# A feed-forward, linear attention, feed-forward layer: narrow products regrouped by tile form, v placed through DRAM, first and last steps written out

## The diff under test

- q, state growth and scores are written in tiles of 32 columns (128x32, and 64x32 for scores) where they were in 128x64 and 64x128; attend stays in 128x32 and 64x32. In the body's new order q is followed by state growth, and attend by the scores of the next step. Attend's wait is split.
- q, scores, state growth, k and v, the output's transposes and its product change PSUM banks.
- v goes to DRAM in two transfers and from there into vbd in four, where sixteen transfers went from tile to tile; the three masked copies of v, before three transfers, are made by ScalarE.
- Each engine has a new body order, and its own list for the first eight (`fill`) and the last (`drain`) iterations. The first eight inputs are loaded without waiting for buffers.

```diff
-        psQ = bank_B0.rearrange("q (g t) -> q g t", g=G)
-        psKV = bank_B1[:, 0:4 * KV].rearrange("q (p n) -> q p n", p=2)
+        psQ = bank_A0.rearrange("q (g t) -> q g t", g=G)
+        psKV = bank_B0[:, 0:4 * KV].rearrange("q (p n) -> q p n", p=2)
         psKT = bank_B1[:, 0:P]
-        psS = bank_B1[:, 0:NC * VW]
+        psS = bank_A1[:, 0:NC * VW]
-        psOT = by_half(bank_A1)
-        psW = bank_A1.rearrange("q (p d) -> q p d", p=2)
+        psOT = by_half(bank_B1)
+        psW = bank_B0.rearrange("q (p d) -> q p d", p=2)
...
+        def run(eng, fill, body, drain):
+            fill()
+            with eng.Fori(FIRST // 2, STEPS // 2) as m:
+                for u in range(2):
+                    def stage(work, lag, *args):
+                        work(m * 2 + u - lag, (u - lag) % 2, *args)
+                    body(stage)
+            drain()
...
             def place_v(k, q):
-                for n in range(NC):
-                    for j in range(J):
-                        sp_eng.dma_start(vbd[j * C:(j + 1) * C, q, :, n, j, 0:HD],
-                                         vaug[n * C:(n + 1) * C, q, :, NC - 1, j, 0:HD], ...
+                sp_eng.wait_ge(A["vaug"], upto(k))
+                for p in range(2):
+                    sp_eng.dma_start(v_scratch[q][:, p].rearrange("s n d -> n s d"),
+                                     vaug[:, q, p, NC - 1].rearrange("q j d -> q (j d)"), ...
+                sp_eng.wait_ge(v_out[q], 32 * (k // 2 + 1))
+                for j in range(J):
+                    sp_eng.dma_start(vbd[j * C:(j + 1) * C, q, :, :, j, 0:HD],
+                                     v_scratch[q].rearrange("s p n (j d) -> j s p n d", j=J)[j][:, :, :, 0:HD], ...
...
             def q_product(k, q, left, d):
                 for g in range(G):
                     for ci in range(CI):
                         for p in range(2):
-                            last = mm(psQ[p * KV:(p + 1) * KV, g, :], wkvq[:, ci, (2 + g) * KV:(3 + g) * KV],
-                                      h2T[:, ci, p, :], start=ci == 0, stop=ci == CI - 1, skip_group_check=True)
+                            for r in range(0, KV, C):
+                                o, w = p * KV + r, (2 + g) * KV + r
+                                last = mm(psQ[o:o + C, g, :], wkvq[:, ci, w:w + C], h2T[:, ci, p, :],
+                                          start=ci == 0, stop=ci == CI - 1, skip_group_check=True, tile_position=(0, o))
...
             def state_growth(k, q, left, d):
                 for p in range(2):
-                    last = mm(psS[p * KV:(p + 1) * KV, :], kf[:, p, :], vaug[:, q, p]..., start=True, stop=True)
+                    for r in range(0, KV, C):
+                        o = p * KV + r
+                        last = mm(psS[o:o + C, :], kf[:, p, r:r + C], vaug[:, q, p]...,
+                                  start=True, stop=True, tile_position=(0, o))
...
             def scores(k, q):
                 for n in range(NC):
-                    for p in range(2):
-                        last = mm(psA[:, p, n], kbd[p * KV:(p + 1) * KV, n].rearrange("q j s -> q (j s)"),
-                                  qf[p * KV:(p + 1) * KV, q, :, n * C:(n + 1) * C], start=True, stop=True)
+                    for j in range(J):
+                        for p in range(2):
+                            last = mm(psA[j * C:(j + 1) * C, p, n], kbd[p * KV:(p + 1) * KV, n, j, :],
+                                      qf[p * KV:(p + 1) * KV, q, :, n * C:(n + 1) * C], start=True, stop=True,
+                                      skip_group_check=True, tile_position=(p * KV, j * C))
...
             def body(stage):                                  # TensorE; the new list
+                stage(ffn_R, 2, f1, tanh_f2, -4)
+                stage(ffn_T, 5, f2, psT2, h2T_out, 2)
+                stage(ffn_V, 2, f1, gate_f2, -4)
+                stage(attend_chunks, 4, kv_out, 1, kT_out, 1)
+                stage(scores_ready, 3, q_out, 0, S_out, -1)   # waits only
+                stage(attend_last_chunk, 4)
+                stage(attend_states, 4)
+                stage(scores, 3)
+                stage(ffn_T, 1, f1, psT1, mixed_f2, -4)
+                stage(ffn_K, 5, f2, relu_f1, 3)
+                stage(output_transpose, 4, O_out, 0)
+                stage(ffn_R, 5, f2, tanh_f1, 3)
+                stage(output_product, 4, O_out, 0)
+                stage(attn_T, 2, mixed_f1, 1)
+                stage(ffn_K, 1, f1, relu_f2, -4)
+                stage(kv_product, 2, W_out, -2)
+                stage(q_product, 2, A_out, -1)
+                stage(state_growth, 3, A_out, 0)
+                stage(ffn_V, 5, f2, gate_f1, 3)
+                stage(k_transpose, 2, oT_out, -2)
+            def drain():                                      # its end
...
+                attend_states(31, 1)
+                ffn_K(29, 1, f2, relu_f2, -1)
+                output_transpose(31, 1, O_out, 0)
+                output_product(31, 1, O_out, 0)
+                ffn_T(30, 0, f2, psT2, mixed_f2, -1)
+                ffn_V(29, 1, f2, gate_f2, -1)
+                ffn_K(30, 0, f2, relu_f2, -1)
+                ffn_R(30, 0, f2, tanh_f2, -1)
+                ffn_T(31, 1, f2, psT2, mixed_f2, -1)
+                ffn_V(30, 0, f2, gate_f2, -1)
+                ffn_K(31, 1, f2, relu_f2, -1)
+                ffn_R(31, 1, f2, tanh_f2, -1)
+                ffn_V(31, 1, f2, gate_f2, -1)
...
+            def mask_v(k, q):                                 # ScalarE
+                act.wait_ge(A["vaug"], upto(k))
+                for n in range(NC - 1):
+                    last = activation(vaug[0:(n + 1) * C, q, :, n], vaug[0:(n + 1) * C, q, :, NC - 1], ACT.Copy)
+                last.then_inc(A["vm"], 1)
```

More of the change, by code:

```diff
@@ L127, in macaron_program @@
         st_carry = sb("st_carry", P, NT + 1, VW)
+        v_scratch = [nc.dram_tensor(f"v_scratch{u}", [C, 2, NC, VW], F32).ap() for u in range(2)]
         den, rden = sb("den", P, 2, J * G), sb("rden", P, 2, J * G)
@@ L204, in macaron_program @@
         LAST = STEPS - 1
-        MAX_LAG = 5
+        FIRST = 8
         DVE_SETUP_STEPS = 5
[L208 to L226, removed]
+        def run(eng, fill, body, drain):
+            fill()
+            with eng.Fori(FIRST // 2, STEPS // 2) as m:
                 for u in range(2):
-                    iteration(m * 2 + u, u)
-            for i in range(STEPS, STEPS + max_lag + 1):
-                iteration(i, i % 2)
+                    def stage(work, lag, *args):
+                        work(m * 2 + u - lag, (u - lag) % 2, *args)
+                    body(stage)
+            drain()
         def has(k):
@@ new lines, in _, with iteration @@
+            LOAD, PLACE, STORE = 0, 3, 7
+            def iteration(i):
+                if EARLY <= i - LOAD <= LAST:
+                    load_next(i - LOAD, (i - LOAD) % 2)
+                if 0 <= i - PLACE <= LAST:
+                    place_v(i - PLACE, (i - PLACE) % 2)
+                if 0 <= i - STORE <= LAST:
+                    store(i - STORE, (i - STORE) % 2)
+            AFTER = STORE + STORE % 2
+            for i in range(AFTER):
+                iteration(i)
+            with sp_eng.Fori(AFTER // 2, STEPS // 2) as m:
+                for u in range(2):
+                    load_next(m * 2 + u - LOAD, (u - LOAD) % 2)
+                    place_v(m * 2 + u - PLACE, (u - PLACE) % 2)
+                    store(m * 2 + u - STORE, (u - STORE) % 2)
@@ L289, in _ @@
+            for i in range(STEPS, STEPS + STORE):
+                iteration(i)
             for u in range(2):
@@ L349, in transposes, with ffn_T, ffn_K @@
                 last.then_inc(done, 1)
[L353 to L364, removed]
+            def ffn_T(k, q, f, ps, left, d):
+                pe.wait_ge(f.s["h"], upto(k))
+                left(k + d)
+                transposes(ps, f.h, f.s["hTp"])
+            def ffn_K(k, q, f, left, d):
                 if f is f1 and isinstance(k, int) and k == 0:
@@ L590, in block_diagonal_k @@
                 act.wait_ge(A["kTp"], upto(k))
+                if isinstance(k, int) and k == 0:
+                    act.wait_ge(consts, 3)
                 if has(k - 1):
@@ L602, in evacuate_output, with fill @@
                 activation(attnT[:], psOT, ACT.Copy).then_inc(A["oT"], 1)
-            def body(stage):
+            def mask_v(k, q):
[3 more added lines that the diff above has]
+                last.then_inc(A["vm"], 1)
+            def fill():
+                normalise_x(0, 0)
+                previous_part(0, 0, f1, psT1)
+                normalise_x(1, 1)
+                k_relu(0, 0, f1)
+                k_square(0, 0, f1)
+                previous_part(1, 1, f1, psT1)
+                normalise_x(2, 0)
+                r_tanh(0, 0, f1)
+                k_relu(1, 1, f1)
+                k_square(1, 1, f1)
+                r_tanh(1, 1, f1)
+                normalise_x1(0, 0)
```

(351 more changed lines are left out.)

446 lines of the change are left out of this document (326 added, 120 removed).

## What the kernel has to compute

```python
x = x + 0.5 * ffn(layernorm(x))          # x: 8 x 1024 x 256
x = x + attn(layernorm(x))
x = x + 0.5 * ffn(layernorm(x))

def ffn(x):
    x_prev = concatenate([zeros, x[:, :-1]], axis=1)
    xr = mu_r * x + (1 - mu_r) * x_prev
    xk = mu_k * x + (1 - mu_k) * x_prev
    return sigmoid(xr @ W_r.T) * (square(relu(xk @ W_k.T)) @ W_v.T)

def attn(x):                             # 16 heads of 16, 4 heads of k and v
    q, k, v = x @ Wq + bq, (x @ Wk + bk) @ Wc @ We, (x @ Wv + bv) @ Wc @ We
    qf, kf = elu(q) + 1, elu(k) + 1      # k and v are repeated over 4 heads of q
    num = einsum('bhsf,bhsfd->bhsd', qf, cumsum(einsum('bhsf,bhsd->bhsfd', kf, v), axis=2))
    den = einsum('bhsf,bhsf->bhs', qf, cumsum(kf, axis=2))[..., None] + 1e-6
    y = x + (num / den) @ Wo + bo
    return (y - mean(y)) / sqrt(var(y) + 1e-5) * gamma + beta
```

## Baseline

| what | value |
|---|---|
| time, median of 3 runs | 740.22 us (738.75 to 742.8) |
| profiled execution: its own time, its span | 742.99 us, 741.2 us |
| TensorE (PE) busy in the span | 697.4 us (94%), 8383 matmuls |
| VectorE (DVE), ScalarE (ACT), GpSimd (POOL) busy | 67%, 58%, 49% |
| middle stretch 380.10 to 401.20 us: PE, DVE, ACT, POOL busy | 21.10, 15.35, 13.22, 11.07 us |
| mean granted TensorE clock | 0.979 of full |

### Its profile

The page is one execution under the profiler, slowest core; times in us unless marked ns, Lnnn a source line. Parts: engine busy times, 40 slices in busy tenths (PEclk is TensorE's granted clock), DMA queues, the critical chain, the costliest instruction groups (busy, mean ns, idle before and its releaser), DMA issues. The chain is left out here.

```text
span 741.2 us, 23468 instructions
## 1 busy us (share of the span) xinstructions
PE 697.4 (94%) x8383; PEld 577.0 (78%) x8383; DVE 497.7 (67%) x1455; ACT 426.5 (58%) x1025; POOL 362.1 (49%) x705
## 2 busy tenths in 40 slices
PE   4667999999999999999999999999999999999865
PEld 3556878888888888888888888888888888888754
DVE  3246677667776776677767766777677767776651
ACT  2344566665666666656666666666666666665522
POOL 4243445455554554555545545555545455554431
PEclk9889899999999999999999999999999999999988
DMA  5011011111111111111111111111011111110110
GB/s 144 1 26 24 11 25 25 39 34 37 38 24 23 37 37 37 32 37 38 23 23 37 37 37 32 37 38 27 20 37 37 37 34 35 38 23 10 25 45 28
DMA packets 76172, 24.50 MB, mean 33 GB/s; under 512 B 58096, under 2 KB 76144, under 8 KB 76144
## 3 DMA queue, kind: packets, MB, share of 16 engines
q1 hardware_dynamic: 75280, 23.97, 13.4%
q10 hardware_dynamic: 864, 0.16, 0.1%
HBM read 10.26 MB, written 8.39 MB: 25 GB/s over the span
## 5 line engine op out<-in xcount | busy, mean ns | idle before, releaser
L337 PE MATMUL bank_K<-f_xk,wkT 128*128 128x256 f32 x512 | 128.3, 396 | 7.5 <-DVE f_xk L706 7.5
L902 POOL TENSOR_TENSOR f_negm<-f_mv,neg_one 128x2 f32<-128x2 f32 x64 | 12.6, 197 | 248.7 <-DVE f_mv L677 248.7
L337 PE MATMUL bank_R<-wrT,f_xr 128*128 128x256 f32 x512 | 130.4, 398 | 0.0
L337 PE MATMUL bank_V<-wvT,f_ka 128*128 128x256 f32 x512 | 124.4, 386 | 0.0
L337 PEld LDWEIGHTS bank_K<-f_xk,wkT 128*128 128x128 f32 x512 | 96.6, 199 | 21.8 <-DVE f_xk L706 8.2
L337 PEld LDWEIGHTS bank_R<-wrT,f_xr 128*128 128x128 f32 x512 | 94.8, 194 | 20.3 <-issue 5.3
L337 PEld LDWEIGHTS bank_V<-wvT,f_ka 128*128 128x128 f32 x512 | 92.3, 190 | 22.8 <-issue 12.8
L718 DVE SCALAR_TENSOR_TENSOR f_t<-f_th,bank_V 128x512 f32<-128x512 f32 x64 | 44.0, 687 | 78.0 <-issue 75.9
L548 ACT ACTIVATE f_w<-f_carry 128x8 f32 (+1 forms) x64 | 13.9, 218 | 101.6 <-PE bank_T L348 101.6
L423 PE MATMUL bank_B<-h2T,wkvq 128*64 128x128 f32 x1024 | 63.0, 276 | 0.0
L337 PE MATMUL bank_A<-wo_p,attnT 128*128 128x256 f32 x256 | 60.6, 379 | 0.0
(11 more groups left out here) (119 smaller groups left out, 1352.3 us busy)
## 6 DMA issues: line engine op xcount, KB each, us to landing
x_in<-in_L_attn_x_dram SPq DMA_DIRECT2D x32, 256.0 KB, 2.8
vbd<-vaug SPq DMA_DIRECT2D x512, 4.0 KB, 1.8
out_dram<-x SPq DMA_DIRECT2D x32, 256.0 KB, 2.1
vaug<-vaug SPq DMA_DIRECT2D x32, 51.0 KB, 2.1
vaug<-vaug SPq DMA_DIRECT2D x32, 34.0 KB, 2.0
vaug<-vaug SPq DMA_DIRECT2D x32, 17.0 KB, 1.9
wk_raw<-in_L_ffn_W_k_dram SPq DMA_DIRECT2D x1, 256.0 KB, 3.9
wr_raw<-in_L_ffn_W_r_dram SPq DMA_DIRECT2D x1, 256.0 KB, 4.4
```

What stands on the lines that cost most here:

```text
L337: last = mm(out_of, lhs_of(ci), rhs_of(ci), start=ci == 0, stop=ci == CI - 1)
L902: g_.tensor_tensor(negm[:], mv[:, :, 0], neg_one[:], ALU.mult)
```

## A guess before measuring

The prediction took TensorE to bound the middle and summed 740 - 12.5 (fewer tile-form changes) - 15 (start) - 8 (end) to about 704 us, range 690 to 722.

## Timing with the edit

Faster: a run takes 4.3% less time than it did.

| | before | after |
|---|---|---|
| median of 4 runs | 740.41 us (738.75 to 742.8) | 709.28 us (706.63 to 710.46) |
| ratio, 95% interval | | 0.957 (0.953 to 0.961) |
| span of the profiled execution | 741.2 us | 707.8 us |
| one step in the loop (start of k and v's product, steps 8 to 28, a twentieth) | 21.145 us | 20.404 us |
| idle time of TensorE, whole span (sum of its waits) | 38.9 us | 27.7 us |

The forecast was 704 us, and the measured time lies within its range. Of the 33.4 us between the two spans, 11.2 are idle time and the other 22 are time that the products held TensorE. Part 2 of the page after, which answers to the earlier trace rows: the first four slices still miss 1.3 slices (now of 17.7 us), the last three 0.8.

A forecast was written before the change was run, and what follows sets the result against it.

The forecast's parts named there:

- TensorE bounds the middle: In the loop's middle steps TensorE is busy throughout, so a step costs the sum of its products, about 21.1 us.
- grouping pays by the number of changes: In the middle, fewer changes of tile form save 0.4 us a step, 12 to 13 us in all.
- the count of nine and five: Changes of tile form in one step on TensorE: nine before, five afterwards.
- The mis-sized term: Price of a tile-form change on TensorE: about 0.1 us, from eight matmuls holding 1.83 us after narrow tiles, 1.72 between full.
- the narrow tiles themselves would change little: In the middle about as many products stay in flight, so the products themselves should cost what they did.
- The ends: First four and last three slices: TensorE misses 31 and 20 us of busy time; 15 and 8 us estimated to go.
- the start 15 us: First four slices: feed-forward products of later steps fill gaps, so about half of the 31 us goes, 15 us.
- the wait that the prediction took to be v's placement: At the start, attend waits 4.90 us, taken to be for v's placement.
- The end was given 8 us: Last three slices: three feed-forward chains overlap where two ran nearly in series, saving 8 of the 20 us.
- The step that failed there: At the end, overlapping three feed-forward chains was compared with two nearly in series before, for 8 us.
- The rival: Shared bank_T, about 5 us between feed-forward transposes: missing the deadline by 2.5 us in 24 steps gives 764 us; slower 0.09.

## Looking back

### Why the prediction was right, and where its terms were not

The main cause of the 31 us, about 20 of them, is that TensorE changes its tile form (the split of its array: 128x128 when full, 128x32 or 64x32 when narrow) five times a step, where it changed nine times. In the loop TensorE was busy throughout, and its granted clock was 1.00 (2.4 GHz), in both kernels, so this shows undiluted: 21.145 us a step before, 20.404 after, 0.741 us for four changes, 17.8 us for the loop's 24 steps. Both directions were tried. Splitting q and scores around full-tile products, four changes more and no wait, made a step of the changed kernel 21.205 us, 0.20 us a change. Putting state growth directly behind q in the kernel before, two fewer, made it 20.800 us, 0.17 us a change. The new PSUM banks and the new order as such leave little: with the old tiles in the new order and banks, three changes fewer than before saved 0.574 us a step, 0.19 us each. Counted on the whole timelines the form changes 182 times after and 291 before, 109 fewer; at 0.185 us each that is 20 us. The products held TensorE 22 us less by the profile. The rest fits the granted clock in the first and last steps: 22.1 us of TensorE's busy time lay at the lower level before (granted clock 0.50, 1.2 GHz), in stretches that began in or just behind a wait, and 15.8 us after; half of the difference, an estimated 3 us, would be its share. No run separates that.

That TensorE bounds the middle and that grouping pays by the number of changes was right, and so was the count of nine and five. The mis-sized term is the price: the prediction took 0.1 us a change, from V's 1.83 us behind narrow tiles against 1.72 us between full ones, and so 12.5 us, where the runs give 0.17 to 0.20 us and about 20. That comparison shows only what the group behind a change loses. The group ahead of it loses as much: V ahead of attend's narrow tiles holds 1.82 us, and R, with a change on both sides, had held 1.92 us twice a step and holds 1.73 us now. The rows of one whole step would have shown that before.

That the narrow tiles themselves would change little was right: with q, state growth and scores in their old sizes and the new order the kernel took 709.53 us, against 709.28. A step was 0.167 us longer there, the price of one change between attend's 64x32 and scores' 64x128.

The ends were put too high. The prediction read 31 us of idle time at the start and 20 at the end from the busy tenths of the slices, but the tenths are cut off: TensorE's idle time in these slices was 26.8 and 16.1 us. It gave the start 15 us; TensorE's idle time up to step 8's product fell by 8.7 us, from 27.6 to 18.9. Some 8 us of that idle time are the wait for the first loads, which stayed (8.1 us before, 7.9 after). The written list of first iterations is worth 7.5 us at the start, measured against iterations made from the new body. The placement of v through DRAM is worth 3.3 us: with sixteen transfers from tile to tile again the kernel took 712.62 us, and the first attend waited 3.99 us. So the wait that the prediction took to be v's placement was just that. The end was given 8 us; idle time behind step 28's product fell by 2.5 us. The step that failed there is the comparison: overlapping three feed-forward chains was set against the old end, but made from the new body the end idles longer. With first and last iterations made from the new body the kernel took 725.99 us, and TensorE stood idle 17.1 us at the end, where it had stood 11.4 in the old kernel and stands 8.9 with the written list. So of the 8.2 us of idle time that the list saves there, 5.7 repay the new body.

The errors, some 8 us too little for the changes and 12 too much at the ends, nearly cancel, together with the few us of the clock that stood in no term. That the time came out only 5 us above the forecast is in that part luck.

The rival, a missed deadline at the transposes' shared bank, did not come about in the changed kernel: 4.69 us of products lie between f2's transposes and f1's (339.63 to 344.32), about as forecast, and its loop has no idle time. That such deadlines are near was seen when f2's V product was taken from between state growth and k's transpose and f1's transposes were put ahead of scores: TensorE then stood idle 0.96 us a step, 0.77 of it waiting for k's features, which have one buffer, four more changes cost about 1.0 us, and the kernel took 756.32 us, slower than before.

### What to carry to other kernels

Where TensorE is the limit, count the changes of tile form in a step and price one by reading the holds of whole groups on both sides of it; then let narrow products stand next to each other, across steps if need be, and keep a full-tile product where it covers a wait between two of them. Cutting the same products into narrower tiles gained nothing here by itself. When a loop's body is reordered, count what its first and last iterations lose by it, and write them out where that is worth the code.

### What the runs showed of the hardware

A change of tile form cost TensorE 0.17 to 0.20 us, also between two narrow forms (64x32 to 64x128, 0.167 us), and the weight load behind a change started with the first matmul, where in the same step a load behind a group of its own form started 0.10 to 0.22 us ahead of its matmul. The Trainium skill, TensorEngine Tiling (Array Packing), Key Properties, says that changing the tiling mode drains the engine; the trace agrees in so far as nothing behind a change starts ahead of it, with those numbers.

TensorE also paused in the first and last steps for nothing that the profile shows, 5.7 us in all after the change, some of it in the middle of a group, as here in four transposes:

```profile
645.32 0.33 PE L407 MATMUL bank_T<-ident,f_h 128*128 128x128 f32 x1
646.87 0.49 PE L407 MATMUL bank_T<-ident,f_h 128*128 128x128 f32 x3 [1.22 <-issue]
```

With the old tiles, whose products take fewer instructions, such pauses came to 1.8 us. Part 3 of the pages counts 28 packets on a queue of kind instruction after the change, 21 with the old tiles and 17 before. That the pauses are waits for code was not tried.
